# Another order for VectorE and for the last round in an eight-round gated attention kernel

## The diff under test

In `around0`: in round 1, v(2,0) is made earlier (pair 4, place 1) and v(2,1) later (pair 6, place 0). In round 7, gfi(6) moves from pair 31 to pair 30, gc(6) from the tail to pair 31, place 0, and ot(7) with it. The context's transposes `ct` move from round 3 to round 5.

VectorE: the context's statistics move from round 1 to round 3, its normalisation from round 2 to round 4. Of the four WgL, the last one moves from pair 6 to pair 7. In rounds 2 and 4, statistics of x(b+3), normalisation and bias of x(b+2) move from the third quarter to the end of the fourth. In round 7, `new_cell(5)` comes at the end of pair 29, `new_cell(6)` at the end of pair 31.

Tail: `cl(7)` comes first; the half of gfi(7) and of gc(7) that works on the cell (`half_gates`) comes before and after kt2, the half on x behind x1(7). `half_gates` starts the matmuls that need only the high half before the low half is there. ScalarE's wH(3) and wH(4) come after kt2.

POOL: `power0` (roots for the next x) comes after the choice of x and cell, and the mask's preparation in round 5. SP: the load of Wo ahead of that of four rows.

```diff
                 second = [[("k", b, 2), ("gc", b - 2)], [("k", b, 3), ("k", n, 0), ("v", n, 1)], [("q", n, 0), ("xc", b - 1)]]
+            second.append([("gfi", b - 1), ("ot", b)])
...
                 second[1].append(first[2].pop(0))
-            second.append([("gfi", b - 1), ("ot", b)])
+            if b == 1:
+                second[0].append(first[2].pop(0))
+                first[2].append(second[1].pop())
+            if b == NB - 1:
+                first[2], second[2] = [("xc", b - 1)], [("gfi", b - 1)]
+                first[3], second[3] = [("gc", b - 1), ("ot", b)], []
             keys = [key for key in (second if place else first)[c] if 0 <= key[1] < NB and (key[0] not in ("xt", "q") or key[1] % 2 == 0)]
-            if place == 1 and c < LT and b == 3:
+            if place == 1 and c < LT and b == 5:
...
         FIRST0 = [("k", 0, 1), ("v", 0, 0), ("v", 0, 1)]
-        AFTER0 = [("gc", NB - 2), ("kt", 0), ("kt", 1), ("wo", NB - 1), ("kt", 2)] + [(n, NB - 1) for n in ("cl", "x1", "gfi", "gc", "xo")]
+        AFTER0 = [("cl", NB - 1), ("kt", 0), ("kt", 1), ("wo", NB - 1), ("kt", 2)] + [(n, NB - 1) for n in ("x1", "gfi", "gc", "xo")]
...
-        J1 = Jobs([bank[i] for i in (4, 5, 0, 1, 6)], [bank[1], bank[6], bank[0]], [bank[i] for i in (4, 5, 3)],
+        J1 = Jobs([bank[i] for i in (4, 5, 0, 1, 6)], [bank[1], bank[6], bank[0]], [bank[i] for i in (1, 3, 2, 6, 0, 1, 4, 5, 3)],
...
             sp.dma_start(Wg_raw[:, :, :], chunks(wgate, 2 * KD)).then_inc(ld_wf, 16)
-            sp.dma_start(last_rows, rows[3 * D:7 * D].partition_broadcast(128)).then_inc(ld_wf, 16)
...
             sp.dma_start(raw_k, wo0).then_inc(ld_wo, 16)
+            sp.dma_start(last_rows, rows[3 * D:7 * D].partition_broadcast(128)).then_inc(ld_wf, 16)
...
             split_ct1()
-            power0(2)
...
             pool.tensor_tensor(halves[1], wide, halves[0].bitcast(F), ALU.subtract).then_inc(wo_split, 1)
+            power0(2)
...
                     power0(b + 2)
-                if b == 1:
+                if b == 3:
...
                     power(rstdc[:, :], mvc[:, :, 1], LT).then_inc(crs, 1)
-                if ahead:
-                    power0(b + 3)
                 if b == 0:
+                    power0(3)
...
                     choose_t(b - 1)
-                if b == 2:
+                if ahead and b:
+                    power0(b + 3)
+                if b == 5:
...
                 for j in pieces:
-                    m = product(J1.bank(key)[0:S, 0:n], [t[:, j, :] for t in xc], [t[:, j, lo:lo + n] for t in Wg],
-                                j == pieces[0] and (key[1] < NB - 1 or j >= KD), j == pieces[-1] and (key[1] < NB - 1 or j < KD))
+                    m = product(J1.bank(key)[0:S, 0:n], [t[:, j, :] for t in xc], [t[:, j, lo:lo + n] for t in Wg], j == pieces[0], j == pieces[-1])
+                return m
+
+            def half_gates(name, pieces, source, start):
+
+                lo, n = GATES[name]
+                dst = J1.bank((name, NB - 1))[0:S, 0:n]
+                pe.wait_ge(h1, J1.high[(source, NB - 1)])
+                for j in pieces:
+                    pe.matmul(dst, xc[0][:, j, :], Wg[0][:, j, lo:lo + n], start=start and j == pieces[0], stop=False)
+                    pe.matmul(dst, xc[0][:, j, :], Wg[1][:, j, lo:lo + n], start=False, stop=False)
+                emptied((source, NB - 1))
+                for j in pieces:
+                    m = pe.matmul(dst, xc[1][:, j, :], Wg[0][:, j, lo:lo + n], start=False, stop=not start and j == pieces[-1])
...
                         pe.wait_ge(wg_split, 2 * KD)
-                    emptied(("xc" if b < NB - 1 else "x1", b))
-                    m = gates(key, range(2 * KD) if b < NB - 1 else range(KD))
+                    if b < NB - 1:
+                        emptied(("xc", b))
+                    m = gates(key, range(2 * KD)) if b < NB - 1 else half_gates(name, range(KD), "x1", False)
                 elif name == "gc":
-                    m = gates(key, range(2 * KD) if b < NB - 1 else range(KD))
+                    m = gates(key, range(2 * KD)) if b < NB - 1 else half_gates(name, range(KD), "x1", False)
...
             for key in AFTER0:
+                if key == ("wo", NB - 1):
+                    half_gates("gfi", range(KD, 2 * KD), "cl", True)
                 if key == ("x1", NB - 1):
-                    pt_wait(HEADS0 - 2)
-                    pt_wait(HEADS0 - 1)
-                    emptied(("cl", NB - 1))
-                    for name in GATES:
-                        gates((name, NB - 1), range(KD, 2 * KD))
-                if key == ("xo", NB - 1):
-                    pe.wait_ge(expd, HEADS0)
+                    half_gates("gc", range(KD, 2 * KD), "cl", True)
...
                     high_ct(b + 2)
-            out_high(NB - 1)
...
                 if key == ("cl", NB - 1):
+                    out_high(NB - 1)
+                if key == ("kt", LT - 1):
...
                 turned(2 * p + 1)
-                if c == 2 and b >= 2:
+                if c == 2 and 2 <= b < NB - 1:
...
                     beside(key)
+                if c == 3 and b == NB - 1:
+                    new_cell(NB - 2)
...
                     put_bias(c // 2)
-                if c == 0 and b == 1:
+                if c == 0 and b == 3:
...
                     dve.tensor_scalar(mvc[:, :, 1], mvc[:, :, 1], 1e-5, None, ALU.add).then_inc(cst, 1)
-                if c == 0 and b == 2:
+                if c == 0 and b == 4:
...
                     dve.tensor_scalar(ssk[:, :], ssk[:, :], 1.0 / DH, 1e-16, ALU.mult, ALU.max).then_inc(kss, 1)
-                if ahead and c in ((1, 3) if b == 0 else (1, 2)):
+                if ahead and c in (1, 3):
...
                     standardise_next(2)
-                if c >= 2 and ahead and b:
-                    standardise_next(b + c)
-                    put_bias(b + c)
+                if c == 3 and ahead and b:
+                    for n in (b + 2, b + 3):
+                        standardise_next(n)
+                        put_bias(n)
...
                     gates_low(p - 2, p - 3)
-                if p == 6:
-                    gates_low(0, 3)
-                    gates_low(1, 4)
+                if p in (6, 7):
+                    gates_low(p - 6, p - 3)
+                if c == 1 and b == NB - 1:
+                    new_cell(NB - 3)
...
             normalise(NB - 1)
-            out_low(NB - 1)
             for key in AFTER0:
-                if key == ("wo", NB - 1):
-                    new_cell(NB - 2)
-                if key == ("cl", NB - 1):
+                if key == ("x1", NB - 1):
                     stats(X[:, NB - 1, :], 1, NB - 1, st1)
-                if key == ("x1", NB - 1):
...
                 beside(key)
+                if key == ("cl", NB - 1):
+                    out_low(NB - 1)
...
             new_cell(NB - 1)

```

## The program it belongs to

```python
x = x + tanh(g_xattn[0]) * L0_xattn(layernorm(x), ctx)        # 8 heads of 64, 361 keys
x = x + tanh(g_ffn[0])   * L0_ffn(layernorm(x))               # gates, see below
x = x + tanh(g_xattn[1]) * L1_xattn(ctx, layernorm(x), mask)  # keys: context, then latents
x = x + tanh(g_ffn[1])   * L1_ffn(layernorm(x))               # 32 experts, top 4, and a shared one

# L0_ffn: a scan over the BATCH axis, x[t] is 100 x 256
ft = sigmoid(xt @ wf.T + c @ uf.T + bf); it = sigmoid(xt @ wi.T + c @ ui.T + bi)
c = ft * c + it * tanh(xt @ wc.T + c @ uc.T + bc)
h = tanh(x @ wo.T + c_final @ uo.T + bo)
```

## The kernel as it stood

| | |
|---|---|
| median of 3 runs | 299.96 us (299.8 to 301.23) |
| the profiled execution | 300.01 us |
| its span, slowest core (core 1) | 298.2 us |
| spans of the others | 294.8 to 296.9 us |
| TensorE busy on core 1 | 270.4 us, 91% |
| VectorE, ScalarE, POOL busy | 190.5, 144.1, 65.0 us |

### Its profile

How to read it: one execution, slowest core, us unless ns; L and a number is a source line. 1 busy time by engine, 2 the same in 40 slices (tenths; PEclk the granted TensorE clock), 3 DMA queues, 4 the chain that set the end, 5 groups by cost and what they waited for, 6 DMA issues and landing times.

```text
span 298.2 us, 5125 instructions; the slowest of 8 cores (294.8 to 298.2 us)
## 1 busy us (share of the span) xinstructions
PE 270.4 (91%) x1904; PEld 207.2 (69%) x1904; DVE 190.5 (64%) x437; ACT 144.1 (48%) x349; POOL 65.0 (22%) x77
## 2 busy tenths in 40 slices
PE   6789979979989999989999999975868988999996
PEld 2468768768868887867987977845655554777774
DVE  1648798767896884786684673566245474986840
ACT  1365745924555463554564554562332360847440
POOL 0181661400162320132040140066050300000000
PEclk9899997999999999999999999995899999999999
DMA  5998681010001001000000000074040049174200
GB/s 116 285 243 320 229 283 48 0 52 0 2 0 52 1 3 50 3 0 2 0 0 3 3 0 2 0 229 195 0 183 28 2 163 332 52 286 157 73 0 14
DMA packets 6300, 25.43 MB, mean 85 GB/s; under 512 B 1068, under 2 KB 1596, under 8 KB 4996
## 3 DMA queue, kind: packets, MB, share of 16 engines
q1 hardware_dynamic: 6276, 25.11, 26.0%
HBM read 25.01 MB, written 0.10 MB: 84 GB/s over the span
## 4 chain that ended last, share of the span: by engine, by line
PE 58%; DVE 19%; issue 9%; ACT 8%; DMA 2%; POOL 2%; POOLq 0%; SPq 0%; DVEq 0%; ACTq 0%
PE bank L530 12%; PE bank L532 10%; PE bank L531 10%; PE bank L553 6%; PE bank L869 5%; PE bank L569 5%; ACT P L923 4%; PE bank L541 3%; DVE nmax L1173 3%; DMA ident<-in_ident_in 2%; DVE kT0L L1137 2%; ACT kT0H L903 2%; DVE PT L1179 1%; DVE bn L1123 1%; PE bank L860 1%
## 5 line engine op out<-in xcount | busy, mean ns | idle before, releaser
L923 ACT ACTIVATE P<-bank,nmax 100x361 f32<-100x361 f32 x64 | 35.4, 559 | 51.5 <-DVE nmax L1173 51.4
L390 POOL TENSOR_TENSOR RS<-MV,nhalf 100x1 f32<-100x1 f32 x18 | 11.2, 620 | 165.8 <-DVE MV L1126 115.7
L1173 DVE TENSOR_REDUCE nmax<-bank 100x1 f32<-100x361 f32 x64 | 31.0, 524 | 2.5 <-PE bank L569 2.4
L1137 DVE TENSOR_TENSOR kT0L<-bank,kT0H 128x362 fp32r<-128x362 f32 x32 | 17.0, 532 | 19.5 <-ACT kT0H L903 19.5
L1179 DVE COPY PT<-bank 128x300 f32<-128x300 f32 x32 | 14.9, 465 | 20.7 <-PE bank L541 20.5
L553 PE MATMUL bank<-PT,v 128*64 128x100 f32 (+1 forms) x384 | 20.3, 266 | 7.6 <-DVE PT L1179 7.6
L1260 DVE TENSOR_TENSOR wL<-w_raw,wH 128x1024 fp32r<-128x1024 f32 x18 | 21.5, 1221 | 8.0 <-ACT wH L903 7.5
L541 PE MATMUL bank<-ident,P 100*128 100x100 f32 x192 | 23.0, 253 | 3.2 <-ACT P L923 3.0
L553 PEld LDWEIGHTS bank<-PT,v 128*64 128x64 f32 (+1 forms) x384 | 18.8, 148 | 9.8 <-issue 9.8
L530 PE MATMUL bank<-WgH,xcH 128*100 128x512 f32 (+1 forms) x64 | 22.6, 352 | 2.3 <-DVE xcL L1137 2.3
L541 PEld LDWEIGHTS bank<-ident,P 100*128 100x128 f32 x192 | 18.9, 141 | 6.3 <-ACT P L923 4.7
(11 more groups left out here) (237 smaller groups left out, 700.0 us busy)
## 6 DMA issues: line engine op xcount, KB each, us to landing
w_raw<-in_wmoe SPq DMA_DIRECT2D x5, 1536.0 KB, 8.7
w_raw<-in_wmoe SPq DMA_DIRECT2D x4, 1024.0 KB, 9.2
cT<-in_ctx_t SPq DMA_DIRECT2D x8, 362.0 KB, 7.4
w_raw<-in_wmoe SPq DMA_DIRECT2D x4, 512.0 KB, 3.9
w_raw<-in_w SPq DMA_DIRECT2D x6, 256.0 KB, 8.2
Wg_raw<-in_wgate SPq DMA_DIRECT2D x1, 1536.0 KB, 13.1
Wlat<-in_wlat SPq DMA_DIRECT2D x1, 768.0 KB, 7.9
X<-in_x SPq DMA_DIRECT2D x1, 600.0 KB
```

What stands on the lines that cost most here:

```text
L923: act.activation(P[:, g % 3, 0:L], SBANK[g % AHEAD][0:S, 0:L], ACT.Exp, bias=nmax[:, g:g + 1], accum_out=esum[:, g:g + 1]).then_inc(expd, 1)
L1137: return dve.tensor_tensor(dst, src, hi.bitcast(F), ALU.subtract)
L1173: dve.tensor_reduce(nmax[:, g:g + 1], SBANK[g % AHEAD][0:S, 0:L], AX.X, ALU.max, negate=True).then_inc(maxed, 1)
```

## Measured

The edit saved 3.1% of the run time.

The median of four runs is 291.27 us (289.01 to 292.88), of the kernel before, in the same comparison, 300.44; the ratio is 0.969, 95% interval 0.962 to 0.976. The forecast was 291.7. The profiled execution took 291.58 us; its slowest core is now core 4, with 289.8 us; the others took 284.9 to 289.6.

The account below looks back on a forecast made before the run. TensorE, busy 91% of the slowest core's span, was taken as the bound, losing time to waits and low clock. 300.01 - 0.6 - 1.65 + 0.5 - 5.08 - 3.2 + 1.7 = 291.68, forecast 291.7 us, range 288.8 to 296.0.

Parts of the forecast that it names:

- Round 1: Round 1: PT comes 2.3 us earlier, but gfi(0) then waits for the last WgL behind cTL; -0.6 us.
- Rounds 2 and 4: Rounds 2 and 4: both waits for PT go as third-quarter statistics, normalisation and bias move behind it; -1.65 us.
- what is shared with POOL: VectorE's new_cell runs beside POOL twice and is stretched, 0.25 us more for each cell; +0.5 us.
- Waits of round 7 and tail: Round 7 and tail: TensorE's waits of 8.83 us are replaced by waits of 3.75; -5.08 us.
- the four waits that were named: Round 7 and tail, new waits: xcL 1.1 us, normalised x 1.7, xcH 0.45, last cell for wL(3) 0.5.
- Clock of round 7: Round 7's last products: without two preceding waits the clock stays up, 6.35 busy us become 3.2; -3.2 us.
- elsewhere: Round 7 or round 1: a remaining wait may bring one slow-clock stretch of 3.4 us, half counted; +1.7 us.
- No slow stretch left: Rival, whole kernel: the sum without its last term, no slow-clock stretch remains; 290.0 us, chance 0.18.
- Weights late: Rival, round 7: a late load for wH(2) holds up gate_c, cell and attention output; +3.8, 295.5 us, chance 0.14.
- No change: Rival, whole kernel: TensorE's work stays, and what it saves in one place it waits elsewhere; 300.0 us, chance 0.06.
- slower: Rival, 200 to 225 us: remaining waits keep the clock at 1.2 GHz through the tail; +11.1, 304.3 us, chance 0.04.

Follow-up runs that it names:

- ctx_back: Changed kernel with context statistics in round 1, normalisation in round 2 and transposes ct in round 3 again; 292.70 us, ratio 0.973.
- r7_only: Kernel before, with only the change's part on round 7 and the tail; 294.42 us, ratio 0.978.
- c3_back: Changed kernel with statistics, normalisation and bias of rounds 2 and 4 in the third quarter again; 292.95 us, ratio 0.973.
- pool_waits: Changed kernel, with POOL's three products of the keys held back until VectorE has made cell(6); 291.11 us, ratio 0.970.
- v_back: Changed kernel with v(2,0) and v(2,1) in their old places of round 1; 292.63 us, ratio 0.972.
- wgl_back: Changed kernel with the last WgL in pair 6 again, ahead of PT; 292.36 us, ratio 0.972.
- wgl_first: Changed kernel with the last WgL ahead of the bias and cTL at the end of pair 7; 289.52 us, ratio 0.965.
- cell_first: Changed kernel with new_cell(6) ahead of VectorE's weight split wL(2); 290.30 us, ratio 0.969.
- tail_fill: Changed kernel with six idle products of 512 columns ahead of x1(7)'s transposes, in the wait for XN; 291.41 us, ratio 0.967.
- halves_late: Changed kernel with gfi(7)'s half on the cell moved behind wo(7) and kt2; 289.33 us, ratio 0.965.
- combo: Changed kernel with the edits of wgl_first, cell_first and halves_late together; 288.85 us, ratio 0.960.
- combo_bias: As combo, with put_bias(1) of round 1 moved from pair 6 to the end of pair 7; 289.33 us, ratio 0.961.

## Review

### Why the prediction was right, and where it was not

*Round 1* (-0.6). The waits fell from 2.03 + 2.10 to 0.49 + 1.28 + 1.70, by 0.66, and gfi(0) does wait 1.70 us for the last WgL. But 1.28 us for PT stayed, so the waits for PT sum to 1.3 us and not to under 1, and the stage gained 1.2 us on core 1 and 1.75 in the median. The term was too small because it took the context's statistics only for 1.34 us ahead of PT. ctx_back shows that they hold up the maxima as well, and are worth 1.44 us at the full clock.

The clock has a part, whose size for the change as a whole stays open. Put back one at a time, the statistics cost 1.44 us, v 1.6 to 1.8 and the WgL 0.6 (the last two with their slow stretch), together about twice what the stage gained: they don't add. Before the change six cores had a slow stretch at 41 to 47 behind the wait for P, core 1 its own at 46.8, and five another near 60; the changed kernel has none in round 1. What the first of them cost can be read on two cores of the kernel before. Core 3 had it from 42.8 to 46.2 us, core 6 had none, and yet core 3 took 26.48 us to gfi(0) and core 6 27.66 (it had come to values0(0) 0.6 us sooner). VectorE's rows stand 0.8 us later on core 6 both beside that stretch and 4.5 us behind it. Core 3, then core 6:

```profile
45.13 0.95 DVE L1248 TENSOR_TENSOR WgL<-Wg_raw,WgH 128x768 fp32r<-128x768 f32 x1
...
50.74 1.06 DVE L1248 TENSOR_TENSOR WgL<-Wg_raw,WgH 128x768 fp32r<-128x768 f32 x1
```

```profile
45.94 0.95 DVE L1248 TENSOR_TENSOR WgL<-Wg_raw,WgH 128x768 fp32r<-128x768 f32 x1
...
51.54 1.05 DVE L1248 TENSOR_TENSOR WgL<-Wg_raw,WgH 128x768 fp32r<-128x768 f32 x1
```

So the stretch didn't hold VectorE up, and by this reading VectorE set the pace: TensorE on core 6 waited 0.50 and 0.34 us more between the two rows, and core 3's was slow instead. The stretch near 60 costs about 1 us: in r7_only the way to gfi(0) is 26.4 us on the two cores without it and 27.3 to 27.5 on the six with it.

*Rounds 2 and 4* (-1.65) *and what is shared with POOL* (+0.5). c3_back gives 1.84 for the first. Rounds 2 to 5 on core 1 together went from 94.48 to 93.09 us: -1.39 against -1.15. (The median over the cores fell by 2.1, as on five of them the slow stretch near 60 had run into round 2.) For rounds 2 and 4 that is right in mechanism and size. What is left, +0.45, fits the second term: VectorE's lines of new_cell in these rounds sum to 5.89 us, and to 5.42 before. But no run puts POOL's order back, so that this is its price is not shown.

*Waits of round 7 and tail* (-5.08). Measured -4.14 (8.83 to 4.69). Three of the four waits that were named stand where they were expected: 1.03 for xcL (forecast 1.1), 1.82 for XN (1.7), 0.52 for xcH (0.45). The fourth, for the last cell (0.5), is 0.3 on cores with the full clock, and none on core 1. What failed is the cell: TensorE waits 0.56 for cell(5) and 0.76 for cell(6), and the prediction had nothing for either. It priced new_cell beside POOL at 0.25 more, from one line at 0.59; here one line of cell(5) takes 0.84 and two of cell(6) take 0.83, double the 0.42, with POOL's product of the chosen row beside the one and its products of the keys beside the others. For cell(6) pool_waits shows that POOL is the cause; for cell(5) it is argued from that. The trace of the kernel before already had a line as long, in round 6, on core 1, with a product of POOL from 172.28 to 173.19 beside it:

```profile
172.51 0.95 DVE L1242 SCALAR_TENSOR_TENSOR entered<-gate_fi,gate_c 100x256 f32<-100x256 f32 x1
```

The Trainium skill (GPSIMD Engine Reference, section 1, Specifications) names contention with POOL for VectorE's instructions with two SBUF inputs; the trace agrees, with 0.83 us beside POOL and 0.42 without it.

*Clock of round 7* (-3.2) *and elsewhere* (+1.7). Right both in size: the stretch 200.4 to 210.6 is gone, and one of 3.4 us (6.8 on core 4) stands behind the new wait of 1.82, on seven cores. For the same 235 matmuls of this stage TensorE was busy 35.33 us on core 1 before; it is 33.64 on core 1 and 32.08 on core 6, which has no slow stretch: by that -3.25 for the old one and +1.56 for the new. The place of the new one was not foreseen: the term looked for it in round 7 or round 1. Stage 7 and tail on core 1 went from 44.22 to 38.33: -5.89, against a sum of the terms of -6.58.

*The sum* was -8.3, the profiled execution gave -8.4. Part of that is luck: of the slowest cores, core 4 after started its rounds 1.6 us earlier than core 1 before (35.27 against 36.85, which had a slow stretch at 12 to 16), and ended its second layer 1.4 us later, since its slow stretch was a double one (213 to 220). The two cancel. So do two of the terms, on core 1: round 1 gave 0.6 us more than was counted, round 7 and tail 0.7 less.

*The rivals.* No slow stretch left: of the eight cores only core 6 shows it. Weights late: wH(2) started at 198.09 with no wait for its load. No change, and slower: no; the tail ran at half clock for 3.4 us, 6.8 on core 4.

Open: why a wait is followed by a slow stretch on one core and not on the next one. The same wait of 1.82 or 1.83 us for XN stands in nine of the traces, and a slow stretch follows it on 57 of their 72 cores: on all eight in c3_back, v_back, wgl_back and wgl_first, on seven in the changed kernel, six in ctx_back, five in cell_first, four in pool_waits and three in r7_only. In the four traces in which the wait is under 0.5 us or gone (tail_fill, halves_late, combo, combo_bias), none of 32 has one there, but for the one behind oTl in combo. So the wait brings it, but not alone. In round 1 the 1.66 of v_back and the 2.15 of wgl_back brought one on six cores each, the 1.70 ahead of gfi(0) on none; 0.56 and 1.03 in round 7 on two in the changed kernel, and on none to seven in the others. Length alone is not the cause. What does differ between cores is the moment at which the wait falls; no run moves that alone.

### What to carry to other kernels

A wait on TensorE costs its own length at most: in v_back one is 1.2 us longer, and where the clock stays up that costs 0.3. But the waits of 1.66, 1.82 and 2.15 us mostly brought another 1.3 to 1.6 us of slow clock behind them. So it can pay to split a long wait into short ones even where their sum hardly changes, as halves_late shows. A slow stretch, too, costs little where another engine sets the pace, as in round 1 of the kernel before. Where a small operation of another engine ends a wait, look at what stands ahead of it in its queue and put it first. On eight cores the time is that of the unluckiest one: compare stages core by core, or a gain of 1 us is lost in the spread. And before an effect is priced from one row of a trace, look for the largest row of its kind.

### What I had not expected of the hardware

VectorE's operation on two SBUF operands (a line of new_cell) and POOL's product slow each other to about half speed: 0.42 to 0.83 us, and 1.75 to 3.13 for three products.

Every slow stretch of these traces is 3.4, 6.8 or 10.2 us long (but for those that the end of the program cuts off), and the same waits bring one on some cores only. With six idle products of 512 columns in the wait for XN, none followed it on any of the eight.
